# The fourth attention's V made in the second layer's attention, its K in the squared-relu feed-forward, its Q in halves in the attention's own block

## The edit

V is projected in the layer norm of the second layer's attention and quantised and turned in that attention's first block. K is projected in the layer norm of the third feed-forward, and quantised, split, turned by DMA transposes and stored beside that feed-forward's own steps; sixteen loads of expert weights are issued there too. `quantise_l3` and `split_store` are gone: Q is projected, quantised and turned at the start of `attention_l3`, in two halves of four tiles, and each head's Q goes from SBUF to SBUF in three copies. All eight loads of the second expert weights are now in the attention.

```diff
-def split_store(core, jobs):
...
-def attention_l1(core, dram, Wq, Wk, Wv, Wo, xs):
+def attention_l1(core, dram, Wq, Wk, Wv, Wo, xs, bv3, VI, SV):
...
                 sp.wait_ge(vc_in, 16)
+                for c in range(NC):
+                    sp.wait_ge(v3_rounded, c + 1)
+                    sp.dma_start_transpose(VI[:, :, c * P:(c + 1) * P], VQ[:, c, :]).then_inc(v3_turned, 16)
+                sp.wait_ge(v3_turned, 16 * NC)
                 sp.dma_start(xs, dram["zero_row"].to_broadcast([xs.shape[0], D])).then_inc(core.xs_cleared, 16)
...
+                            if n >= 4:
+                                pe.wait_ge(v3_out, (n - 4) // 2 + 1)
...
             def _(act):
+                for c in range(NC):
+                    act.activation(VF[:, c, :], core.PS[:, 4 + 2 * c:6 + 2 * c, :].rearrange("p b n -> p (b n)"),
+                                   ACT.Identity, bias=bv3[:, c:c + 1]).then_inc(v3_out, 1)
...
+                    if n == 2:
+                        act.wait_ge(v3_inverse, 1)
+                        for c in range(NC):
+                            act.activation(VF[:, c, :], VF[:, c, :], ACT.Identity, bias=core.magic[:, 0:1],
+                                           scale=RV[:, c:c + 1]).then_inc(v3_ratio, 1)
+                    if n == 4:
+                        for c in range(NC):
+                            act.wait_ge(v3_ratio, c + 1)
+                            act.activation(VQ[:, c, :], VF[:, c, :], ACT.Identity, bias=core.magic[:, 1:2]
+                                           ).then_inc(v3_rounded, 1)
...
             def _(dve):
+                chain = Chain(dve, core.sem("dve_chain"))
+                dve.wait_ge(v3_out, NC)
+                chain(dve.tensor_reduce(SV, VF[:, :, :], axis=AX.X, op=ALU.max, apply_absolute_value=True))
+                chain(dve.tensor_scalar(SV, SV, 1.0 / 127.0, 1e-8, ALU.mult, ALU.max))
+                dve.reciprocal(RV[:, :], SV).then_inc(v3_inverse, 1)
...
-def ffn_relu2(core, W1, W2):
+def ffn_relu2(core, W1, W2, bk, k16, experts, spare):
...
+            @block.sync
+            def _(sp):
+                for dst, src in experts[:SOON]:
+                    sp.dma_start(dst, src).then_inc(core.experts_in, 16)
+                def turn(i):
+                    sp.wait_ge((k_high, k_middle, k_low)[i], NT // 2)
+                    if i >= 2:
+                        sp.wait_ge(k_stored[i - 2], 16 * NC)
+                    sp.dma_start_transpose(KT[i % 2], KP[:, i].rearrange("p t d -> p (t d)")).then_inc(k_turned[i], 16)
+
+                def store(i):
+                    sp.wait_ge(k_turned[i], 16)
+                    for c in range(NC):
+                        sp.dma_start(k16[8 * c:8 * c + 8, 16 * i:16 * i + 16, :],
+                                     KT[i % 2].rearrange("p (t c) n -> p t c n", c=NC)[:, :, c, :]).then_inc(k_stored[i], 16)
+
+                turn(0)
+                turn(1)
+                store(0)
+                store(1)
+                turn(2)
+                store(2)
+                for dst, src in experts[SOON:]:
+                    sp.dma_start(dst, src).then_inc(core.experts_in, 16)
+                for i in range(PARTS):
+                    sp.wait_ge(k_stored[i], 16 * NC)
...
                 pe.wait_ge(squared, HC)
+                pe.wait_ge(k_copied, NT // 2)
...
+                    if 11 <= n <= 14:
+                        b = n - 11
+                        act.wait_ge(k_back, b + 1)
+                        act.activation(pair(KP[:, 0], b), pair(KB, b), ACT.Copy).then_inc(k_high, 1)
+                    if 13 <= n <= 16:
+                        b = n - 13
+                        act.wait_ge(k_rest, b + 1)
+                        act.activation(pair(KP[:, 1], b), pair(KR, b), ACT.Copy).then_inc(k_middle, 1)
...
+                def key_step(n):
+
+                    if n < 4:
+                        dve.tensor_tensor(pair(KB, n), core.bank(4 + n).rearrange("p (t d) -> p t d", d=D),
+                                          bk.unsqueeze(1).to_broadcast([P, 2, D]), ALU.add).then_inc(k_copied, 1)
+                    elif n < 8:
+                        b = n - 4
+                        dve.wait_ge(k_copied, b + 1)
+                        dve.tensor_reduce(SK[:, 2 * b:2 * b + 2, :].rearrange("p t h -> p (t h)"), heads(KB, b), axis=AX.X,
+                                          op=ALU.max, apply_absolute_value=True).then_inc(k_maxed, 1)
...
+                    elif n <= 13:
+                        b = n - 10
+                        dve.wait_ge(k_inverse, 1)
+                        dve.tensor_tensor(heads(KB, b), heads(KB, b), of_heads(IV, b), ALU.mult).then_inc(k_ratio, 1)
+                        dve.wait_ge(k_ratio, b + 1)
+                        dve.tensor_scalar(pair(KB, b), pair(KB, b), MAGIC, -MAGIC, ALU.add, ALU.add).then_inc(k_whole, 1)
+                        dve.wait_ge(k_whole, b + 1)
+                        dve.tensor_tensor(heads(KB, b), heads(KB, b), of_heads(SK, b), ALU.mult).then_inc(k_back, 1)
...
                     dve.tensor_tensor(H[:, th, k, :], R[:, n % 2, :], R[:, n % 2, :], ALU.mult).then_inc(squared, 1)
+                    key_step(n)
+                key_step(16)
+                key_step(17)
...
-def quantise_l3(core, Wq, Wv, bq, bk, bv, QI, KF, VI, SQS, SV, experts):
...
-def attention_l3(core, qs, ks, VI, SQS, experts, all_experts):
+def attention_l3(core, Wq, bq, ks, VI, SQS, experts, all_experts):
...
+                def load_k(h):
+                    sp.dma_start(K[0:ROWS, h % RING, :], ks[h]).then_inc(q_in[h % RING], 16)
+
+                def load_q(h):
+                    for i in range(PARTS):
+                        sp.dma_start(Q[HD * i:HD * (i + 1), h % RING, :], QT[HD * (h % 8):HD * (h % 8 + 1), h // 8, :]
+                                     ).then_inc(q_in[h % RING], 16)
...
                 sp.wait_ge(cleared, 2)
                 for h in range(RING):
-                    load(h)
+                    load_k(h)
+                for dst, src in experts[:QUICK]:
+                    sp.dma_start(dst, src).then_inc(core.experts_in, 16)
+                sp.wait_ge(out_a, 2)
+                for h in range(RING):
+                    load_q(h)
+                sp.wait_ge(out_v, 2)
...
+                for half in range(2):
+                    project_tokens(pe, core, core.XT, Wq, D, 0, range(4 * half, 4 * half + 4)).then_inc(projected, 1)
+                for half in range(2):
+                    pe.wait_ge(q_whole, half + 1)
+                    for c in range(NC):
+                        for j in range(4):
+                            ins = pe.transpose(core.bank_bf16(4 + 2 * half + c)[:, j * P:(j + 1) * P],
+                                               QI[:, 4 * half + j, c * P:(c + 1) * P], core.identb[:, :])
+                        ins.then_inc(q_turned, 1)
+                pe.wait_ge(out_a, 2)
+                pe.wait_ge(out_v, 2)
...
-        layer_norm(core, loads)
-        attention_l1(core, dram, w["L1wqT"], w["L1wkT"], w["L1wvT"], w["L1woT"], scratch["xs"])
+        layer_norm(core, loads, ahead_features=Wv3)
+        attention_l1(core, dram, w["L1wqT"], w["L1wkT"], w["L1wvT"], w["L1woT"], scratch["xs"], bv3, VI[:, :, :],
+                     SV[:, :])
...
+        layer_norm(core, loads, ahead=Wk3)
...
+        ffn_relu2(core, w["L2W1"], w["L2W2"], bk3, scratch["k16"], first_half, core.W[0][:, 5 * D:4352])
...
-        layer_norm(core, [], w["L3Wk"])
+        layer_norm(core, [])
...
-                quantise_l3(core, w["L3Wq"], w["L3Wv"], w["L3bq"][:, 0, :], w["L3bk"][:, 0, :], bvt,
-                            QI[:, :, :], KF[:, :, :], VI[:, :, :], SQS[:, :], SV[:, :], first_half + second_half[2:])
-                split_store(core, [
-                    (QI[:, :, :], D, 1, lambda i, c: scratch["q16"][8 * c:8 * c + 8]),
-                    (KF[:, :, :], D, PARTS, lambda i, c: scratch["k16"][8 * c:8 * c + 8, 16 * i:16 * i + 16, :])])
-            attention_l3(core, scratch["q16"], scratch["k16"], VI, SQS, second_half[0:2],
+            attention_l3(core, w["L3Wq"], w["L3bq"][:, 0, :], scratch["k16"], VI, SQS[:, :], second_half,
                          16 * len(first_half + second_half))
```

More of the change, by code:

```diff
@@ L54, in __init__ @@
         self.ln_eps = self.sb(ctx, "ln_eps", [P, 1], F32)
+        self.magic = self.sb(ctx, "magic", [P, 2], F32)
         self.ST = self.sb(ctx, "ln_st", [P, NT, 6], F32)
@@ L136, in _ @@
                 dve.memset(core.ln_eps[:, :], LN_EPS)
+                for i in range(2):
+                    dve.memset(core.magic[:, i:i + 1], (MAGIC, -MAGIC)[i])
                 for t in range(NT):
@@ L1539, in attention_l1 @@
         RZ = core.sb(ctx, "l1_RZ", [P, NT], F32)
+        VF = core.sb(ctx, "l3_vf", [P, NC, TOK], F32)
+        VQ = core.sb(ctx, "l3_vq", [P, NC, TOK], BF16)
+        RV = core.sb(ctx, "l3_rv", [P, NC], F32)
```

(134 more changed lines are left out.)

105 lines of the change are left out of this document (3 added, 102 removed).

## The program it belongs to

```python
def _fq_sym(x, axis):
    s = jnp.max(jnp.abs(x), axis=axis, keepdims=True) / 127.0
    s = jnp.maximum(s, 1e-08)
    return clip(round(x / s), -127.0, 127.0) * s
def _L3_xattn_ref(x, cond, Wq, bq, Wkv, bkv, Wp, bp):      # 16 heads of 16
    q = x @ Wq + bq
    k, v = split(cond @ Wkv + bkv)
    q = _fq_sym(q * 0.25, axis=-1)      # one scale per token and head
    k = _fq_sym(k, axis=-1)
    v = _fq_sym(v, axis=2)              # one scale per feature, over all tokens
    attn = _fq_unsigned(softmax(q @ k.T), axis=-1)
    return (attn @ v) @ Wp + bp         # over all 1024 tokens
x = x + _L1_xattn_ref(_layernorm(x), ..., ctx_2048, ...)
x = x + _L1_ffn_ref(_layernorm(x), ...)
x = x + _L2_xattn_ref(_layernorm(x), ctx_2048, ...)
x = x + _L2_ffn_ref(_layernorm(x), ...)          # squared relu, RMS norm
x = x + _L3_xattn_ref(_layernorm(x), ctx_2048, ...)
x = x + _L3_ffn_ref(_layernorm(x), ...)          # 8 experts, top 2
```

## Baseline

| | before |
|---|---|
| time, median of 3 runs | 1148.74 us (1146.13 to 1152.38) |
| profiled execution, its own time | 1146.27 us |
| its span, first to last instruction | 1144.3 us |
| mean granted TensorE clock | 0.851 |
| PE busy | 931.5 us (81%) |
| DVE busy | 620.5 us (54%) |
| ACT busy | 539.3 us (47%) |
| POOL busy | 254.8 us (22%) |
| from the start of the layer norm of the fourth attention to its end | 619.8 to 631.4 us |
| from there to the first maximum of the fourth attention | 631.4 to 690.2 us |

### Profiler output for the unedited kernel

The page is one execution under the profiler, slowest core; times in us unless marked ns, Lnnn a source line. Parts: engine busy times, 40 slices in busy tenths (PEclk is TensorE's granted clock), DMA queues, the critical chain, the costliest instruction groups (busy, mean ns, idle before and its releaser), DMA issues. The chain is left out here.

```text
span 1144.3 us, 15734 instructions
## 1 busy us (share of the span) xinstructions
PE 931.5 (81%) x5518; PEld 555.4 (49%) x5544; DVE 620.5 (54%) x1284; ACT 539.3 (47%) x807; POOL 254.8 (22%) x299
## 2 busy tenths in 40 slices
PE   5698887997895458899699547787776699999998
PEld 3244436665584144444367332343344556666665
DVE  4577745545145976354413938999996441111124
ACT  3166673222125745688431247998986122222211
POOL 4011000000000003144231104767675031000023
PEclk9599998998998689999899856555655799999999
DMA  3613301001480005765100936665653311111012
GB/s 124 146 34 77 84 12 42 0 1 51 103 63 28 0 17 177 185 139 81 47 1 1 349 129 120 129 108 112 107 100 70 111 46 60 43 46 46 28 46 84
DMA packets 116494, 90.07 MB, mean 79 GB/s; under 512 B 77829, under 2 KB 104655, under 8 KB 114639
## 3 DMA queue, kind: packets, MB, share of 16 engines
q1 hardware_dynamic: 111570, 81.87, 30.6%
q0 software_dynamic: 1536, 4.20, 1.2%
q10 hardware_dynamic: 3312, 3.02, 0.8%
HBM read 57.66 MB, written 16.38 MB: 65 GB/s over the span
## 5 line engine op out<-in xcount | busy, mean ns | idle before, releaser
L2268 ACT ACTIVATE sb_l_E<-PS,sb_l_NB,sb_L3SQS 128x1024 uint8<-128x1024 f32 x128 | 154.5, 1207 | 23.0 <-DVE sb_l_NB L2280 13.5
L2277 DVE TENSOR_REDUCE sb_l_NM<-PS 128x1 f32<-128x1024 f32 x128 | 155.4, 1214 | 3.8 <-PE PS L2247 3.8
L2247 PE MATMUL PS<-sb_l_K,sb_l_Q 128*128 128x512 bf16 x232 | 115.7, 590 | 43.0 <-ACT sb_l_E L2268 33.9
L2224 POOL CAST sb_l_ET<-sb_l_EP 128x1024 bf16<-128x1024 uint8 x128 | 129.4, 1043 | 64.1 <-DMA sb_l_EP<-sb_l_E 59.6
L682 DVE TENSOR_REDUCE sb_negmax<-PS 128x2 f32<-128x512 f32 x128 | 84.1, 689 | 32.2 <-PE PS L532 31.9
L1468 ACT ACTIVATE sb_hidden<-PS 128x512 f32<-128x512 f32 x39 | 23.3, 598 | 164.5 <-PE PS L1422 164.5
L1503 DVE TENSOR_TENSOR sb_hidden<-sb_hidden,PS 128x512 f32<-128x512 f32 x39 | 26.8, 687 | 125.1 <-ACT sb_hidden L1468 125.1
L2257 PEld LDWEIGHTS PS<-sb_L3VI,sb_l_ET 128*128 128x128 bf16 x1024 | 56.1, 113 | 69.1 <-issue 56.1
L668 ACT ACTIVATE sb_E<-PS 128x1024 f32<-128x1024 f32 x64 | 65.5, 1024 | 42.8 <-PE PS L595 42.8
L1422 PE MATMUL PS<-sb_L3w,sb_block_xT 128*128 x184 | 82.8, 592 | 0.0
L991 ACT ACTIVATE sb_E<-PS 128x1024 f32<-128x1024 f32 x64 | 65.3, 1024 | 24.7 <-PE PS L899 21.0
(11 more groups left out here) (342 smaller groups left out, 1748.3 us busy)
## 6 DMA issues: line engine op xcount, KB each, us to landing
sb_Q<-q SPq DMA_DIRECT2D x48, 192.0 KB
sb_L3w<-L3w SPq DMA_DIRECT2D x16, 512.0 KB, 9.5
sb_K<-k SPq DMA_DIRECT2D x24, 192.0 KB
sb_W2E<-L3w SPq DMA_DIRECT2D x8, 512.0 KB, 9.4
q<-sb_q_parts SPq DMA_DIRECT2D x12, 256.0 KB, 2.4
xs<-zero_row SPq DMA_DIRECT2D x1, 2944.0 KB, 47.9
sb_block_x<-xs SPq DMA_DIRECT2D x23, 128.0 KB, 2.2
ys<-sb_block_y ACTq DMA_DIRECT2D x23, 128.0 KB, 2.4
```

The source lines that it names most:

```text
L2224: return eng.tensor_copy(ET[:, u % CRING], EP[:, u // 2 % TRING, :, :, u % 2])
L2247: ins = pe.matmul(core.bank(2 * (n % SRING) + half), Q[:, h % RING, t * P:(t + 1) * P], K[:, h % RING, half * HALF:(half + 1) * HALF], sta ...
L2268: act.activation(E[:, n // 2 % ERING, :, n % 2], S(n), ACT.Exp, bias=NB[:, n:n + 1], scale=scale_of(h, t), accum_out=ZS[:, n:n + 1]).then_ ...
L2277: dve.tensor_reduce(NM[:, n:n + 1], S(n), axis=AX.X, op=ALU.max, negate=True).then_inc(maxed, 1)
```

## Measured

The kernel now needs 2.5% less time.

The changed kernel takes 1119.99 us (median of 4 runs, 1118.78 to 1122.41), the one before 1150.56 us (median of 4, 1146.13 to 1155.61): a ratio of 0.9747 with a 95% interval of 0.972 to 0.9775, so 2.5% faster. The profiled executions took 1119.06 and 1146.27 us, with spans of 1117.3 and 1144.3 us.

What follows compares the result with a forecast made beforehand. It took the stretch before the fourth attention as serial and the attention as set by ScalarE. Terms: -38 - 6 + 5 + 6 + 2.5 + 1 = about -29 us, so 1119 us, between 1109 and 1132.

Steps and rivals of the forecast that it cites:

- The main cause: Between last layer norm and fourth attention nothing overlaps, 58.8 us to the first row maximum; only Q would stay there.
- The stretch with Q alone: Ahead of the fourth attention: attention starts after about 20.5 us instead of 58.8, 38 us saved.
- half a projection: Start of Q's block ahead of the fourth attention: half of Q's projection takes 3.6 us.
- V's projection in its new place: Layer norm of the second attention: V's 7.03 us projection, half ahead of the transposes, half behind, costs 6 us.
- The passes over V: Second attention: V's passes should fit beside its projections, which keep TensorE busy; no cost was charged.
- K's projection: Leaves the layer norm before Q's block, about 6 us saved; costs 5 us in the layer norm ahead of the feed-forward.
- K's passes in the feed-forward: Third feed-forward: they meet GpSimd's sums and end late, two transposes and six stores behind the block: 2 to 3 us.
- The attention itself: Fourth attention: set by ScalarE's 128 exponentials at 1.207 us; more copies and expert loads on its queue cost 1 us.
- The strongest rival of the forecast: Fourth attention: 128 units each wait 0.28 us more for the transposes' queue, 36 us back, 1160 us; slower had chance 0.03.

## Looking back

### Why the time came out as forecast, and which steps did not

**The main cause was named rightly: work left a stretch in which nothing overlaps.** In the kernel before, Q, K and V were quantised, split and stored in two blocks in which every step waited for the one before, 58.7 us up to the fourth attention's first row maximum. In the changed kernel it is 22.4 us. Moving pieces alone shows whose the 36.3 us are: with V alone moved the stretch was 52.7 us, with K alone 39.0, with both 31.7, with Q also in the attention's block but as one whole 26.1, and with Q in halves 22.4. So 27.0 us are K's and V's work that left the path (net of a projection of Q that ran 1.9 us longer with both moved, 8.99 us for 7.14), 5.6 us the two blocks and the trip through DRAM that Q no longer makes together with the multiply that went from GpSimd to VectorE, and 3.7 us the halves. Each is read from one trace of each kernel. Whole kernels say the same: V alone 7.3 us faster than before, K alone 10.2, both 17.5.

**The stretch with Q alone: 38 us forecast as saved, 36.3 measured.** The forecast added half a projection, two halves of VectorE's passes and the way to the first maximum. The sum of the passes was right: 5.3 us from the first half's first pass (646.26) to the second's (651.56), where 5 was said. What was off is half a projection: 3.6 us was taken from a projection of 7.14, but the first pass began 5.5 us after the block's start. The granted clock was 0.50 of full speed, the 1.2 GHz level, in the layer norm ahead of it, whose transposes came after 15.6 us in which TensorE did nothing, and 0.80 on average during the projection. In the kernel whose feed-forward ends without K's third part, the clock was 1.00 in that window, the projection 7.14 us, and the stretch 21.2.

**V's projection in its new place: 6 us forecast as a cost, at most 1 measured.** This step failed. It took a projection's length as its price. Before, the layer norm of the second attention ended with its weight loads: the issuing queue waited 7.4 us for them, and TensorE stood idle for 3.66 us before the next block. After, the loads took as long (7.2 us), but the queue then waited another 3.2 us for TensorE: V now ends this layer norm, and the next block starts 11.6 us after the layer norm instead of 8.7. V's second half, 3.60 us, takes the place of the idle time. Its first half, 6.08 us, delays the transposes from 282.16 to 286.98, but they then take 1.91 us instead of 3.56, and the Q and K projections behind them 13.97 instead of 15.41: TensorE comes to both working, at a granted clock of 1.00 (the 2.4 GHz level), where it came to both from idle time at 0.53 and 0.50 (near and at the 1.2 GHz level). Up to the first scores of this attention V costs 1.4 us (33.5 us from the start of the layer norm instead of 32.1). The whole stage, from the layer norm to the end of the attention, takes 75.1 us after and 75.6 before; over the six traces of kernels with V there it is 74.8 to 75.1, over the two without it 74.1 and 75.6. The passes over V fit beside the projections, as forecast.

**K's projection: 5 us forecast as a cost in its new layer norm, 4.2 measured, and 6 us forecast as gained in the old one, 5.4 measured.** The feed-forward behind it also began at the full clock, and its compute, up to VectorE's last statistics, became 1.6 us shorter: 59.3 us instead of 60.9.

**K's passes in the feed-forward: 2 to 3 us forecast as a cost, 10.1 measured.** This term was mis-sized. The mechanism was named (K's passes end late, with transposes and stores behind the block) but the chain was not laid out in time. VectorE had K's third part ready at 614.1, but one queue issues everything in order: the stores of the first two parts took it until 620.9, and it came to the third part's transpose at 621.04. The code also has that transpose wait for the first part's stores, which use the same buffer; the queue shows no wait for them here. The transpose and its landing took until 626.9, two stores 2.25 us more, and their landing some 4. Nearly all of that stands behind 622.5, where the compute was done. Without the third part, and with the expert loads issued first, the wait fell from 12.0 to 3.0 us and the kernel to 1109.93 us; with the loads alone moved it stayed at 11.6 us and 1120.73. So the third part's chain costs about 9 us, and the six loads behind it nothing. That the third part's turn ahead of the second part's stores would shorten the chain wasn't tried.

The DMA rows suggest why each store is slow. The expert loads of this block moved 352 to 430 GB/s in the last slices before the layer norm. From 609 to 629 us, where K is turned and stored, 10,211 of 10,212 packets were under 512 bytes and the rate, while anything moved, was mostly 90 to 250 GB/s. The Trainium skill says in *DMA: Bandwidth & Descriptors* (section Specifications) that a transfer needs at least 512 bytes to run at line rate. The rows agree, since K's stores write runs of 128 bf16 numbers, 256 bytes. That longer runs would have cured it wasn't tried.

**The attention itself: 1 us forecast as a cost, 0.0 measured.** The queue that issues the transposes now carries three copies of Q a head instead of one load, and six expert loads between the transposes instead of two; from the first maximum to the output projection it took 191.5 us both times. The strongest rival of the forecast, that each unit would wait 0.28 us more for this queue, did not come true. GpSimd's waits for the transposes, without its first one, which began ahead of the attention, are 48.0 us before and 50.2 after. ScalarE has 154.5 us of exponentials in both.

**The sum.** Two errors of opposite sign, some 6 us too dear for V and 8 too cheap for the feed-forward, left -29 us forecast against -27.0 in the spans and -30.6 in the medians. The number, 1119 us forecast and 1119.99 measured, was right to 1 us partly by luck; the main term was right by its rows.

### What to carry to other kernels

Work whose inputs are known early should leave a stretch in which nothing overlaps, and its price in the new place is not its length but what it adds to the wait that ends last there: V's 7 us projection took the place of a wait for weights, kept TensorE at its faster clock level, and cost at most 1 us. When a chain of DMAs goes with it, lay the chain out in time, with the order on its queue, each landing and each reuse of a buffer: one part that is turned after the engines are done cost 9 us here, where K's projection cost 4.2 in its new place and V's at most 1. Look for such a tail with one run that leaves the last part out.

### What the runs showed of the hardware

A VectorE operation on two tensors in SBUF waited for a GpSimd sum that also reads SBUF. Three lines of the timeline of the changed kernel in the feed-forward, GpSimd's sum, VectorE's multiply beside it, and a multiply of the same form with GpSimd idle:

```profile
587.11 1.27 POOL L1989 TENSOR_TENSOR sb_h_sq_sum<-sb_h_sq_sum,sb_h_sq 128x512 f32<-128x512 f32 x1 [4.47 <-ACT sb_h_sq L2010]
587.15 1.77 DVE L2043 TENSOR_TENSOR sb_XN<-sb_XN,sb_W 128x512 f32<-128x512 f32 x1
...
589.42 0.69 DVE L2047 TENSOR_TENSOR sb_XN<-sb_XN,sb_l_sk 128x512 f32<-128x512 f32 x1
```

The form takes 0.69 us when GpSimd is idle and 1.77 beside a sum of 1.27. A maximum over 128 x 512 numbers of the same tensor, one input, took 0.68 us beside such a sum. The Trainium skill states both in *SBUF — State Buffer* (section Who interferes with whom): an operation with two SBUF inputs contends with a GpSimd instruction that reads SBUF, and tensor_reduce doesn't. The trace agrees. Most of these waits fell into time that VectorE had to spare, but not all: the last subtraction ahead of K's middle part took 1.75 us instead of 0.68 beside GpSimd's last sums, and the issuing queue was waiting for that part, 3.0 us in all. So it put about 1 us, an estimate from these rows, into the chain that ends the feed-forward.

TensorE's clock after an idle stretch did not follow from the length of the stretch alone. After 15.6 us of idle time and 3.7 us of transposes the projection of Q took 8.89 us in the changed kernel. It took 8.99 us with Q's old blocks kept, 9.13 with Q taken as one whole and 9.17 with all expert loads first, after 15.2 to 15.8 us. With K alone moved it took 7.14 us, at a granted clock of 1.00, after 16.1 us of idle time and the same transposes; the granted clock in the layer norm was 0.59 there and 0.50 in the changed kernel. One trace of each kernel does not tell whether the difference belongs to the kernel or to the execution.
